# Reordering the on-chip buffers of a two-layer gated cross-attention and expert kernel

## The edit

No instruction is added, removed or reordered. Only the order of the allocations changes, and so the addresses. Worked out from the sizes, in bytes within a partition:

| tensors | start before | start after | remainder by 64 before, after |
|---|---|---|---|
| `x`, then `xT_hi`, `xT_lo`, `cT_hi`, `cT_lo` | 5,472 | 4,224 | 32, 0 |
| `ident` and the small statistics | 4,224 | 86,144 | 0, 0 (`ident`) |
| `loaded` | 87,392 | 87,040 | 32, 0 |
| `cosT`, `sinT` | 95,584 | 95,584 | 32, 32 |
| `raw_big` and what follows in the first block | 103,776 | 104,864 | 32, 32 |
| `early_w` | 111,968 | 112,480 | 32, 32 |
| `xn1`, `weight`, `l1_ctx`, `l1_k` and the ring places on them | 128,352 | 130,848 | 32, 32 |

```diff
+        x = sb("x", [P, NB, E])
+        xT_hi = sb("xT_hi", [P, KC, T], F32R)
+        xT_lo = sb("xT_lo", [P, KC, T], F32R)
+        cT_hi = sb("cT_hi", [P, KC, T], F32R)
+        cT_lo = sb("cT_lo", [P, KC, T], F32R)
         ident = sb("ident", [P, P])
         gates = sb("gates", [P, 4])
         stats = sb("stats", [P, NB, 6])
...
+        loaded = sb("loaded", [P, KC, E])
         g_in = [sem(f"g_in_{n}") for n in ("wk", "wq")]
         scales = sb("scales", [P, KC, NG])
...
         shift = sb("shift", [P, NB])
-        x = sb("x", [P, NB, E])
-        xT_hi = sb("xT_hi", [P, KC, T], F32R)
-        xT_lo = sb("xT_lo", [P, KC, T], F32R)
-        cT_hi = sb("cT_hi", [P, KC, T], F32R)
-        cT_lo = sb("cT_lo", [P, KC, T], F32R)
-        loaded = sb("loaded", [P, KC, E])
...
             sinT = sb("sinT", [P, T], ctx=phaseA)
+            closed_key = sb("closed_key", [P, NB, S], I8, phaseA)
+            masked = sb("masked", [P, 1], ctx=phaseA)
+            key_scale = sb("key_scale", [P, 1], ctx=phaseA)
             raw_big = sb("raw_big", [P, 4 * 512], ctx=phaseA)
...
-            closed_key = sb("closed_key", [P, NB, S], I8, phaseA)
-            masked = sb("masked", [P, 1], ctx=phaseA)
-            key_scale = sb("key_scale", [P, 1], ctx=phaseA)
...
+        best = sb("best", [P, NB, 8])
+        best_at = sb("best_at", [P, NB, 8], U32)
         early_w = sb("early_w", [P, EARLY, KC, E])
+        numbers = sb("numbers", [P, P])
+        pair_codes = sb("pair_codes", [P, NB, TOP])
+        wts, place = (sb(n, [P, NB, TOP]) for n in ("wts", "place"))
...
+        gw = sb("gw", [P, KC, NX])
         xn = kept("xn1", [P, 2, E])
...
         at_far = sb("at_far", [P, NB * TOP, P], F32R)
-        best = sb("best", [P, NB, 8])
-        best_at = sb("best_at", [P, NB, 8], U32)
-        numbers = sb("numbers", [P, P])
...
-        gw = sb("gw", [P, KC, NX])
```

More of the change, by code:

```diff
@@ L833, in program @@
         last_xn = words[:, :, :, :].bitcast(F32).rearrange("p a c n -> p (a c) n")
+        best = sb("best", [P, NB, 8])
+        best_at = sb("best_at", [P, NB, 8], U32)
         early_w = sb("early_w", [P, EARLY, KC, E])
+        numbers = sb("numbers", [P, P])
+        pair_codes = sb("pair_codes", [P, NB, TOP])
+        wts, place = (sb(n, [P, NB, TOP]) for n in ("wts", "place"))
+        place_row = sb("place_row", [P, SLOTS], I32)
+        place_token = sb("place_token", [P, SLOTS], I32)
+        owner_at = sb("owner_at", [P, 17], I32)
+        b1 = sb("l1_bias", [P, 2, KC])
+        l1max, l1nb, l1sum, l1inv, l1scale = (sb(f"l1_{n}", [P, 4]) for n in ("max", "nb", "sum", "inv", "scale"))
+        ediff, edp1, winv = (sb(n, [P, NB]) for n in ("ediff", "edp1", "winv"))
+        gw = sb("gw", [P, KC, NX])
         xn = kept("xn1", [P, 2, E])
```

## The program it belongs to

```python
# L0_xattn: 32 heads of 128, 8 key/value heads, rotary, mask, softmax, output product
x = x + tanh(g_xattn[0]) * L0_xattn(layernorm(x), ctx, ctx, pos, mask, Wq, Wk, Wv, Wo)
# L0_ffn: W = (W_q - zeros) * scales * scale2 * mask;  out = xn @ W.T + bias
x = x + tanh(g_ffn[0]) * L0_ffn(layernorm(x), W_q, scales, zeros, mask, scale2, bias)
# L1_xattn: one head of 512, softmax(Q K.T / sqrt(512)) @ ctx
x = x + tanh(g_xattn[1]) * L1_xattn(layernorm(x), ctx, Wq1, bq, Wk1, bk)
# L1_ffn: 32 experts of 512x512, the best 2 of each token
logits = xn @ gate_w.T;  w, idx = top_k(logits, 2);  w = softmax(w)
x = x + tanh(g_ffn[1]) * sum_k w[k] * (xn @ expert_w[idx[k]].T + expert_b[idx[k]])
```

## Baseline

| what | before |
|---|---|
| device time, median of 3 runs | 912.56 us |
| the three runs | 911.42 to 912.81 us |
| the profiled execution: time, span | 911.42 us, 909.6 us |
| PE (TensorE matmul) busy | 832.7 us, 92% |
| PEld (weight load) busy | 698.9 us, 77% |
| DVE (VectorE) busy | 656.7 us, 72% |
| ACT (ScalarE) busy | 397.5 us, 44% |
| POOL (GpSimd) busy | 431.2 us, 47% |
| DMA moved | 91.13 MB, mean 100 GB/s |

### Its profile

The page is one execution under the profiler, slowest core; times in us unless marked ns, Lnnn a source line. Parts: engine busy times, 40 slices in busy tenths (PEclk is TensorE's granted clock), DMA queues, the critical chain, the costliest instruction groups (busy, mean ns, idle before and its releaser), DMA issues. The chain is left out here.

```text
span 909.6 us, 13118 instructions
## 1 busy us (share of the span) xinstructions
PE 832.7 (92%) x4337; PEld 698.9 (77%) x4337; DVE 656.7 (72%) x1300; ACT 397.5 (44%) x1009; POOL 431.2 (47%) x386
## 2 busy tenths in 40 slices
PE   4878999999999999999999999987989998989980
PEld 3766888888888888888888888766878686777860
DVE  4766888867778876778776788775372667999975
ACT  4634334324325434425433433443124437878970
POOL 5488447535536634626642643402020158875630
PEclk9999999999999999999999999998999969999995
DMA  8402201101201100200300120006000657999707
GB/s 330 159 1 93 70 1 59 59 1 47 70 1 46 69 0 0 98 18 0 115 0 0 46 93 1 1 1 261 35 11 2 237 190 248 352 325 348 305 35 277
DMA packets 23642, 91.13 MB, mean 100 GB/s; under 512 B 6577, under 2 KB 7089, under 8 KB 15777
## 3 DMA queue, kind: packets, MB, share of 16 engines
q1 hardware_dynamic: 17440, 81.00, 24.4%
q0 software_dynamic: 6144, 9.46, 2.9%
HBM read 86.23 MB, written 14.68 MB: 111 GB/s over the span
## 5 line engine op out<-in xcount | busy, mean ns | idle before, releaser
L361 POOL TENSOR_TENSOR qT<-straight,turned 128x512 f32<-128x512 f32 x64 | 82.6, 1290 | 144.9 <-DVE turned L572 144.6
L458 ACT ACTIVATE probs<-bank,negmax 128x128 f32<-128x128 f32 x256 | 90.7, 366 | 130.0 <-DVE negmax L583 130.0
L572 DVE TENSOR_TENSOR turned<-bank,sinT 64x512 f32<-64x512 f32 x160 | 110.1, 688 | 2.2
L129 PE MATMUL bank<-wo_hi,oT_hi 128*128 128x512 f32 x256 | 101.3, 396 | 8.3 <-DVE oT_lo L596 6.3
L129 PE MATMUL bank<-xT_hi,wq_hi 128*128 128x512 f32 x256 | 105.1, 410 | 1.0 <-POOL wq_lo L340 1.0
L131 PE MATMUL bank<-xT_hi,wq_lo 128*128 128x512 f32 x256 | 100.7, 394 | 0.0
L131 PE MATMUL bank<-wo_hi,oT_lo 128*128 128x512 f32 x256 | 100.5, 392 | 0.0
L130 PE MATMUL bank<-wo_lo,oT_hi 128*128 128x512 f32 x256 | 100.3, 392 | 0.0
L130 PE MATMUL bank<-xT_lo,wq_hi 128*128 128x512 f32 x256 | 100.2, 392 | 0.0
L465 ACT ACTIVATE pT_hi<-bank 128x512 fp32r<-128x512 f32 x64 | 38.3, 599 | 132.1 <-PE bank L738 132.1
L570 DVE TENSOR_TENSOR straight<-bank,cosT 128x512 f32<-128x512 f32 x80 | 55.3, 691 | 45.5 <-PE bank L131 40.5
(11 more groups left out here) (228 smaller groups left out, 2092.7 us busy)
## 6 DMA issues: line engine op xcount, KB each, us to landing
ring<-in_ew SPq DMA_DIRECT2D x28, 1024.0 KB, 8.6
raw_big<-in_wq SPq DMA_DIRECT2D x8, 1024.0 KB, 4.8
raw_big<-in_wo SPq DMA_DIRECT2D x8, 1024.0 KB, 4.7
early_w<-in_ew SPq DMA_DIRECT2D x8, 1024.0 KB, 8.9
ring<-picked SPq DMA_DIRECT2D x8, 512.0 KB, 7.2
raw_k<-in_wk SPq DMA_DIRECT2D x8, 256.0 KB, 5.0
ctx_raw<-in_ctxT SPq DMA_DIRECT2D x4, 512.0 KB, 6.1
raw_v<-in_wv SPq DMA_DIRECT2D x8, 256.0 KB, 4.9
```

Source lines behind the costliest of these rows:

```text
L129: nc.tensor.matmul(out_, hi, r_hi, start=start, stop=False)
L361: nc.gpsimd.tensor_tensor(dst, straight[:, k, :], turned[:, k, :], ALU.add).then_inc(rope_sum, 1)
L458: ex = nc.scalar.activation(probs[:, u % 2, h, :], bank_scores[u % 2][:, h * S:(h + 1) * S], ACT.Exp, bias=negmax[:, u % UNITS, h:h + 1], ...
L572: last = nc.vector.tensor_tensor(turned[dst, k, :], bank[src, :], sinT[src, tok], ALU.mult)
```

## A guess before measuring

Bounds: TensorE from 130 to 530 us; DMA with the ring's work around 780 to 840 us. TensorE 0, ring arithmetic 0, transfers about 1.2 us either way left 912.56 us, leaning faster to 912.2; range 908.5 to 914.5.

## Timing with the edit

The kernel now needs 0.55% more time.

The changed kernel took 917.3 us at the median of 16 runs, the kernel before 911.59 us in its 16 runs. The ratio is 1.0055, with a 95% interval of 1.004 to 1.007: slower by 3.6 to 6.4 us. The difference of the two medians, 5.7 us, lies in that. The prediction was 912.2 us with a range up to 914.5 us.

The account below looks back on a forecast made before the run.

Parts of the forecast that it names:

- TensorE stage 0: From 130 to 530 us, where TensorE is occupied throughout, the new addresses were to change the matmuls' time by 0.
- The evidence from the ring: At the ring, 56 high parts from nine places last 1047 to 1064 ns, read as no address sensitivity; ring arithmetic 0.
- Nothing loses its alignment: Over all tensors, none loses alignment and the largest gain some: a small lean to faster, from 912.56 to 912.2 us.
- The way to slower: In the 96% busy DMA stretch, ring transfers (8.6 us each) reordered or 2% later, adding 2.5 us, for 915.1 us.
- The chances: For the whole kernel: faster by over 0.2% 0.27, within 0.2% 0.58, slower by over 0.2% 0.15.

## Review

### Why the prediction was wrong

**The main cause.** A large product here reads a moving operand (the 512 columns that stream through TensorE) and a stationary one (the 128 by 128 piece that is loaded into it first). The kernel before had, by its tensors' sizes, a whole multiple of 512 bytes between the two for every large product. The change put 288 bytes (first block) and 160 bytes (second) on top of that for all products of `xT` or `cT` with weights. Such matmuls of 512 columns then start 232 to 236 ns apart instead of 227 to 231. They stand where TensorE is occupied for all of every 100 us, so each ns is passed on: the first block's 460.21 us became 462.30, and the dense layer with the second attention went from 85.89 to 87.69 us. Over all matmuls the sum is 4.1 us, and the measured loss is 3.6 to 6.4 us. The granted clock is no rival here: it was 1.00 from the first landmark at 118 to 120 us to the one at 578 to 583 us in all eight layouts. The cause is shown from both sides. Restoring the distances with two pads, in the new order and at new addresses, gave 460.28 us and a sum of 0.13 us (ratio 1.0013, interval 0.999 to 1.0036, so that the time alone would leave room for part of the loss and the matmuls decide). Breaking them in the old layout with a single pad of 32 bytes gave 462.43 us and a sum of 3.88 us (ratio 1.0038, interval 1.0019 to 1.0057), while a pad of 256 bytes in the same place gave 460.19 us (ratio 1.0005). And 165 products that stand deep in a chain of their kind took 226 or 227 ns each in the three layouts with whole multiples of 256 bytes, and 230 to 236 ns in the five others.

**"TensorE stage 0" was the step that failed.** The prediction saw rightly that from 130 to 530 us only the pace of the matmuls counts, and then set their change to nothing, because it saw no term in 392 and 410 ns that was the price of an address. No row of the kernel before could show the size, since all its distances were whole multiples of 512 bytes. But that is no ground for nothing, and a bound was to be had from the number of matmuls: some 960 matmuls of 512 columns in the first block and 290 in the second read a moved tensor against one not moved with it, so each ns on one of them is worth 1.25 us. Worked out from the starts, matmuls of 512 columns cost 3.59 us more in the first block and 1.46 us in the second; those of 256 columns gave back 1.04 us.

**The evidence from the ring was of the wrong engines and the wrong kind.** The prediction took it as a sign against any price of an address that ScalarE and VectorE were equally fast at all places of the ring, the buffer through which the expert weights come in. ScalarE's and VectorE's instructions on the ring did last the same whatever the place, before (1047 to 1064 ns) and after (1046 to 1064 ns). That says nothing of TensorE, each of whose products needs two tensors. And in the kernel before, the ring's places all lie whole multiples of 512 bytes from each other, so the rows could not have shown what turned out to matter.

**"Nothing loses its alignment" looked at each tensor by itself.** The prediction leaned to faster because the largest tensors went from 32 past a multiple of 64 bytes to a multiple. The alignment of a tensor to 64 bytes had no effect that could be found: with everything at a multiple of 64 the kernel lost 0.39%, with everything at 32 past it in the new order 0.38%. What was lost was a relation between two tensors.

**The way to slower was sought in the transfers.** The prediction's way to a loss was that the transfers of the experts' weights would land later. They didn't change in kind: 8.5 against 8.6 us for an expert's weights, 342 GB/s in the busiest stretch in both. In single traces the opening (117.8 to 120.1 us to the first landmark), the router stretch (44.1 to 47.2 us) and the experts (127.8 to 133.6 us) do differ, the experts by more than the cause itself, but not with the layout: the two padded layouts that lose nothing show such swings too. For the router stretch the traces say what it is. It took 44.1 us in the four of the eight traces whose mean granted clock was 0.81 there, two of them of layouts that lose, 45.7 us in the three with 0.78, and 47.2 us in the one with 0.71, and that one is a layout that loses nothing. So the 1.6 us by which the changed kernel's trace is longer there are the clock of that execution; no run shows that the layout brings it about. At the experts the two longest traces, 133.6 us, had a mean clock of 0.97 there against 1.00 in those of the kernel before and the changed one; the rest of these swings has no cause shown. Only the stretches ruled by TensorE repeat for one set of distances: the first block within 0.15 us, the dense layer with the second attention within 0.6 us. The part of the measured loss that the matmul sum doesn't cover, 0.9 us at the middle of the interval, is within the measurement's width.

**The chances.** With 0.58 on no change and 0.15 on slower, and a range ending at 914.5 us, the forecast gave little room to a mechanism that it had not excluded for the busiest engine. Even its own way to slower, by late transfers to 915.1 us, lay outside its range. That some chance stood on slower is no credit to the argument, since that way was not the one that came.

The Trainium skill's page "TensorE: Matmul & The Clock Gate", section "Wait — 56ns, not 53.3ns?", gives 215.7 ns from start to start for 512 columns at the full clock. The traces here show 226 or 227 ns in straight chains of fp32r products, with a weight load for every matmul, and 230 to 236 ns at distances that don't suit. With the page's figure every layout would take the same time, and the measurement decides that they don't. The page "SBUF — State Buffer", section "A bandwidth-pool intuition that's wrong (but worth ruling out)", has a second independent read port for the loading of weights. The spacing of matmuls here does depend on where the two operands lie against each other, 226 or 227 ns against 230 to 236. These runs don't look inside the memory, so whether it is the two reads that get in each other's way is not shown.

### What to carry to other kernels

When buffers are reordered or a small tensor is put between large ones in a kernel bound by TensorE, look at the distance between the moving and the stationary operand of the main products. Here a whole multiple of 256 or 512 bytes was 1 to 3% faster per matmul of 512 fp32r columns than the offsets tried (32, 160, 288 and 320 bytes), which is some 0.4 to 0.6% of the kernel, and a pad restored it. To find such a cause, don't compare busy shares, which stay at 100%; subtract the starts of the same matmul in both traces, at both ends of a stretch in which the engine never waits and the granted clock is the same, and then the start-to-start times by pair of operands.

### What the runs showed that was not expected

- The distance acts by the value and not as "aligned or not". In the second block at 192 bytes off, the products with `l1_w` were 228 to 232 ns apart, while at 160 and 32 bytes off it was 232 to 236; the dense layer's were 233 to 235 ns apart at all three. The direction may be what differs: with `l1_w` the activations are the moving operand, in the dense layer the weights are. Counted from the stationary to the moving operand by 512, the dense layer at 192 bytes off and the first block's `wq` products at 320 bytes off have the same remainder, 192, and both took some 233 ns. No run tests the direction by itself.
- Products of 256 columns (`wv` against `cT`) go the other way: 119.9 ns at whole multiples of 512, 116.9 ns in the changed kernel (`wv_lo`). Over 384 of them that gives back 1.0 us.
- Even at a whole multiple of 512 the times scatter, but only near a change of work. In the kernel before, two `xT_lo` products shortly behind the score products take 235 and 224 ns, the same in seven groups of eight, while those deep in a chain take 226 or 227. The place counts and not the address alone: one product with the same operands took 236 ns in the opening group, behind a `wv` product, and 226 or 227 ns in the seven others, behind another `wq` product.
- A product can suffer from its neighbour. The first of the `pT` products went from 227.9 to 232.3 ns in the changed kernel, though the distance of its own operands is as before. Behind a product of `xT` it went from 226.7 to 232.4 ns (38 times), behind one of `wo` from 226.7 to 226.8 (6 times). So the distance that counts need not be that between the two operands of one product. In the long chains one product's distance is by 512 that of the next, and the runs don't tell the two apart.
- Why the distance matters inside the chip, and whether 128 bytes would do, stays open. No distance of 128 bytes was tried.
